# A recommendation tower: last one-hots and tile 3's products in another order, ids spread by products of 128 rows

**Profiler page.** How to read it: one execution, slowest core, us unless ns; L and a number is a source line. 1 busy time by engine, 2 the same in 40 slices (tenths; PEclk the granted TensorE clock), 3 DMA queues, 4 the chain that set the end, 5 groups by cost and what they waited for, 6 DMA issues and landing times.

```text
span 109.4 us, 3633 instructions
## 1 busy us (share of the span) xinstructions
PE 99.4 (91%) x1573; PEld 85.1 (78%) x1573; DVE 61.4 (56%) x122; ACT 52.4 (48%) x98; POOL 67.1 (61%) x71
## 2 busy tenths in 40 slices
PE   3999997999999993999999979999999897779892
PEld 3688775868888893899899876997999796668790
DVE  5499988699999969399805005523123502034222
ACT  6485999079979769407001335441131541133110
POOL 6777878877778778777777777777777500000000
PEclk9999999999999999999999999999999999999999
DMA  1899999997199999521222221221112200000000
GB/s 22 215 349 311 327 358 354 338 313 229 46 210 333 338 245 216 156 61 48 52 52 51 54 54 48 64 61 48 54 48 66 58 8 0 6 6 0 0 0 1
DMA packets 8224, 14.22 MB, mean 130 GB/s; under 512 B 2050, under 2 KB 4590, under 8 KB 8209
## 3 DMA queue, kind: packets, MB, share of 16 engines
q1 hardware_dynamic: 6289, 10.07, 30.4%
q0 software_dynamic: 1920, 3.94, 13.8%
HBM read 14.00 MB, written 0.00 MB: 128 GB/s over the span
## 4 chain that ended last, share of the span: by engine, by line
PE 71%; POOL 10%; DVE 8%; issue 6%; ACT 3%; POOLq 0%; DVEq 0%; ACTq 0%
PE ps L798 12%; PE ps L822 11%; POOL rows L270 9%; PE ps L747 9%; PE ps L750 8%; PE ps L767 7%; PE ps L789 7%; PE ps L771 6%; PE ps L872 5%; PE ps L815 3%; DVE lo L513 3%; PE ps L879 2%; PE ps L810 2%; DVE onehot L531 1%; ACT feat L402 1%
## 5 line engine op out<-in xcount | busy, mean ns | idle before, releaser
L270 POOL DMA_INDIRECT rows<-in_gather_tables,index x60 | 65.4, 1089 | 18.6 <-issue 17.7
L747 PE MATMUL ps<-onehot,hi 128*128 128x512 f32 (+2 forms) x60 | 24.9, 414 | 0.9 <-DVE onehot L531 0.9
L750 PE MATMUL ps<-onehot,lo 128*128 128x512 f32 (+2 forms) x60 | 24.1, 401 | 0.0
L402 ACT ACTIVATE feat<-ps 128x384 f32<-128x384 f32 (+2 forms) x17 | 8.5, 507 | 27.7 <-PE ps L789 27.7
L531 DVE TENSOR_SCALAR onehot<-ids_rep,row_no 128x1024 fp32r<-128x1024 int32 (+2 forms) x29 | 18.4, 682 | 2.9 <-POOLq L275 1.5
L767 PE MATMUL ps<-onehot,hi 128*128 128x256 f32 (+1 forms) x64 | 16.9, 299 | 1.9 <-DVE onehot L547 1.9
L771 PE MATMUL ps<-onehot,lo 128*128 128x256 f32 (+1 forms) x64 | 15.8, 282 | 0.0
L798 PE MATMUL ps<-feat 128*32 128x26 f32 x1024 | 13.5, 194 | 2.4 <-ACT feat L402 1.8
L798 PEld LDWEIGHTS ps<-feat 128*32 128x32 f32 x1024 | 11.3, 110 | 5.3 <-ACT feat L402 2.5
L747 PEld LDWEIGHTS ps<-onehot,hi 128*128 128x128 f32 (+2 forms) x60 | 11.7, 195 | 4.4 <-DVE onehot L531 2.0
L513 DVE TENSOR_TENSOR lo<-raw,hi 128x1024 fp32r<-128x1024 f32 (+3 forms) x15 | 14.2, 967 | 1.4 <-ACT hi L356 1.0
(11 more groups left out here) (53 smaller groups left out, 91.9 us busy)
## 6 DMA issues: line engine op xcount, KB each, us to landing
raw<-in_tbl SPq DMA_DIRECT2D x8, 448.0 KB
ids_rep<-in_ids_oh SPq DMA_DIRECT2D x4, 512.0 KB, 6.5
rows<-in_gather_tables,index POOLq DMA_INDIRECT x60, 3.4
w_pairs_sb<-in_w_pairs SPq DMA_DIRECT2D x1, 702.0 KB
raw<-in_tbl SPq DMA_DIRECT2D x2, 320.0 KB, 4.3
raw<-in_tbl SPq DMA_DIRECT2D x2, 256.0 KB
w_dense_sb<-in_w_dense SPq DMA_DIRECT2D x1, 512.0 KB
w_sb<-in_w SPq DMA_DIRECT2D x1, 512.0 KB
```

The source lines that it names most:

```text
L270: pool.indirect_dma_start(out=rows[:, u % ROW_BUFS, m, :], out_offset=None, in_=gather_tables, in_offset=bass.IndirectOffsetOnAxis(ap=inde ...
L747: nc.tensor.matmul(ps_lookup[g][:, j], hi[0:k, RING_AT[i] + c], matrix, start=(c == 0), stop=False)
L750: last = nc.tensor.matmul(ps_lookup[g][:, j], lo[0:k, RING_AT[i] + c], matrix, start=False, stop=(c == CHUNKS[i] - 1))
```

**Timings so far.**

- median of 3 runs: 112.84 us (110.28 to 113.55)
- the profiled execution: 111.17 us, span 109.4 us, clock 1.0
- TensorE busy: 99.4 us (91% of the span)
- VectorE, ScalarE, GpSimd busy: 61.4, 52.4, 67.1 us
- chain that ended last: PE 71%, POOL 10%, DVE 8%, issue 6%, ACT 3%
- one of the last one-hots (L547, 16 of them): 0.764 us
- low part (L513), high part (L356), mean: 0.967, 0.853 us
- evacuation of a unit (L402): 0.507 us
- slowest waits in total: ACT feat L402 for PE 27.7 us, DVE h L589 for PE 12.3 us

**Computes.**

```python
combined = jnp.concatenate([dense[:, None, :], sparse], axis=1)        # 512 x 27 x 128
interactions = jnp.einsum('bfd,bgd->bfg', combined, combined)
z = jnp.concatenate([dense, interactions[:, iu, ju]], axis=1)          # iu, ju: f < g
h = jnp.concatenate([z, dense], axis=1)                                # 607 columns
h = jnp.maximum(h @ W_top1 + b_top1, 0.0)                              # 512
h = jnp.maximum(h @ W_top2 + b_top2, 0.0)                              # 256
y = h @ W_top3
```

**Modification.** The last two one-hots of the first half move ahead of and between the two last low parts. In tile 3, units 17 and 18 are transposed ahead of the Gram groups that stood before them, units 19 and 20 ahead of the third group, layer 2 of tile 2 is cut in two around the fourth group, and the transposition of the pairs comes ahead of layer 3 of tile 2; ScalarE's and VectorE's lists follow. The ids are spread by products over 128 partitions, the rows from 3 on being zero, and two warm-up products follow them in place of four.

```diff
-        ids_real = sb("ids_real", [SPREAD, B], f32r)
-        select = sb("select", [SPREAD, SPREAD, P], f32r)
+        ids_real = sb("ids_real", [P, B], f32r)
+        select = sb("select", [P, SPREAD, P], f32r)
...
-                nc.scalar.activation(select[:, :, :], ident[0:SPREAD, 0:SPREAD].unsqueeze(2).to_broadcast([SPREAD, SPREAD, P]),
+                nc.scalar.activation(select[:, :, :], ident[:, 0:SPREAD].unsqueeze(2).to_broadcast([P, SPREAD, P]),
...
             unit_evacuate(20)
+            h2_first_half(2)
             pack_tile(3)
-            h2_first_half(2)
...
+            nc.vector.memset(ids_real[:, :].bitcast(f32), 0.0).then_inc(ids_blank, 1)
             dve.wait_ge(row_no_i_ready, 4)
...
-            nc.vector.tensor_copy(ids_real[:, :], ids_rows[:, :]).then_inc(ids_real_ready, 1)
+            dve.wait_ge(ids_blank, 1)
+            nc.vector.tensor_copy(ids_real[0:SPREAD, :], ids_rows[:, :]).then_inc(ids_real_ready, 1)
...
             let_gathers_in(24)
+            last_one_hots(0, 6, 7)
             low_part(9, 0)
             let_gathers_in(25)
+            last_one_hots(0, 7, 8)
             low_part(10, 0)
-            let_gathers_in(26)
-            last_one_hots(0, 6, 8)
             let_gathers_in(27)
             last_one_hots(1, 0, 8)
...
             h2_second_half(2)
+            zt_evacuate(3)
             y_evacuate(2)
-            zt_evacuate(3)
...
-            def layer2(t):
+            def layer2(t, m0=0, m1=M2):
...
-            warm_up(4)
+            warm_up(2)
...
             layer1_second_half(2)
+            unit_transpose(17)
             gram_products(3, 0)
-            unit_transpose(17)
+            unit_transpose(18)
             gram_products(3, 1)
-            unit_transpose(18)
-            gram_products(3, 2)
             unit_transpose(19)
             unit_transpose(20)
+            gram_products(3, 2)
+            layer2(2, 0, 1)
             gram_products(3, 3)
-            layer2(2)
+            layer2(2, 1, 2)
             last_layer1_dense(range(M1))
+            zt_transpose(3)
             layer3(2)
-            zt_transpose(3)
             last_layer1_pairs()
```

More of the change, by code:

```diff
@@ L198, in tower @@
         index_ready, dense_weights_ready = sem("index_ready"), sem("dense_weights_ready")
+        ids_blank = sem("ids_blank")
         ids_real_ready, select_ready, ids_spread, ids_rep_ready = (sem("ids_real_ready"), sem("select_ready"),
@@ L859, in last_layer1_pairs @@
                         last.then_inc(h1a_done, 1)
-            def layer2(t):
+            def layer2(t, m0=0, m1=M2):
                 if t == 0:
                     pe.wait_ge(w23_landed, 48)
[L864 to L867, removed]
+                if m0 == 0:
+                    pe.wait_ge(h1a_out, t + 1)
+                    if t == TILES - 1:
+                        pe.wait_ge(y_out, t)
+                for m in range(m0, m1):
                     for c in range(M1):
```

**Estimate beforehand.** TensorE was taken to bound the kernel nearly everywhere, busy 91% of the span. 112.84 - 1.6 (middle) - 1.9 (tail) + 0.1 (memset) = 109.4 us, leaning to 109.1, range 106.9 to 110.9.

**Outcome.** Run time went down by 2.7%.

The changed kernel takes 107.93 us (107.03 to 108.18, 10 runs) where the kernel before takes 111.41 us (110.25 to 113.55, 10 runs): the ratio is 0.9726, with an interval of 0.9681 to 0.9771. The ratio leaves out runs that lie more than 1.5% above the fastest of their kernel, so it is not the quotient of the two medians. The profiled execution took 108.70 us, more than any of the timed runs, with a span of 106.9 us against 109.4; a second trace further down has one of 105.8.

The account below looks back on a forecast made before the run.

Parts of the forecast that it names:

- Middle: First half's last one-hots: TensorE's wait of 1.89 us shrinks to a stall of about 0.25; gain 1.6 us.
- the sum: Whole kernel: 112.84 less 1.6 and 1.9, plus 0.1, gives 109.4 us.
- Tail: Tile 3's Gram-group waits (0.61, 0.61, 0.57 us) and the pair products' 0.38 get covered; gain 1.9 of 2.17.
- Front: Id spreading and warm-up at the start: about 1 us of TensorE freed, but nothing gained.
- The 0.1 us for the memset: At the start, the memset fills VectorE's idle time at 1.4 us and may push the first gather by 0.1 us.
- The way to slower: At the start, clock rises near 17 us, some 30 products slow; kernel near 114.5 us; chance of over 2% slower 0.04.

**Why the prediction was nearly right, and what it left out.**

The prediction was 109.1 us (106.9 to 110.9) from 112.84, a ratio of 0.967. The measured ratio is 0.9726 (0.9681 to 0.9771) in the first comparison, with 107.93 us against 111.41, and 0.9599 (0.9540 to 0.9657) in a second, with 107.09 against 112.10. The main cause is that TensorE, busy for over 90% of the span, lost two groups of waits: one in the middle for a one-hot (1.89 us) and four in the tail (2.17 us). Beside the kernel with the front put back alone, which took 107.20 us, the kernel with the last one-hots put back alone took 108.95 us at full granted clock, and the one with tile 3's order put back alone 109.04 us. The two parts make 3.6 us of the 3.9 that lie between 107.20 and the 111.10 us of the kernel before at full clock.

**Middle: the sum had 1.6 us gained, with a wait of 0.25 us left.** The mechanism held. Two traces of the changed kernel show the wait at 0.64 and at 0.19 us and tile 0's turn 1.35 and 1.71 us earlier. Putting the one-hots back costs 1.75 us at full clock. What the sum didn't have is that this stretch depends on a near tie between GpSimd and VectorE: where the gather at 35.7 us took 1.48 us instead of 0.94, VectorE, which is held in step with the gathers, came to its low part 0.34 us later.

**What the sum left out: the clock behind the middle wait.** With the one-hots put back, one run of four had a mean granted clock of 0.984 and took 110.88 us in place of 108.95. Its trace shows the clock at half from about 45.3 to 48.7 us, behind the wait that ended at 43.89. The kernel before had 0.984 or 0.985 in 15 of the 22 runs beside the experiments, and their median is 112.3 us, against 111.1 for the seven at full clock. None of 41 runs with the shorter wait had it. So of the 5 us between the medians of the kernel before and the changed one in the second comparison, one is this clock.

**The starting point.** The waits were read from a trace of full clock and 111.17 us, and were taken off a median of 112.84, to which belong runs of 112.84 and 113.55 us, as long as those in which the clock had fallen. Taken off 111.17 the same sum gives 107.8 us. That is most of why the changed kernel came out 1.2 us below the forecast of 109.1. That the ratio fitted is partly luck: the forecast gain of 3.7 us lies between the 3.5 and the 5.0 us of the two pairs of medians, and the latter hold about 1 us of the clock, which the sum didn't count.

**Tail: the sum had 1.9 of 2.17 us gained.** All four waits went, and the packing was covered as forecast, but the step "each evacuation now has a transposition or a Gram group to hide behind" took TensorE's own instruction supply as free.
**Front: nothing gained, 0.1 us lost.** Right as to the gain: near 17.1 us TensorE waits 0.64 to 0.68 us for a one-hot in every kernel, with 128 rows or 3 and with two warm-up products or four, because VectorE and the gathers set that time. The 0.1 us for the memset was not seen: the first gather starts at 3.03 us against 3.08.

**The way to slower: a clock that rises only near 17 us.** It came the other way round. The spacing of the products of 512 columns fell to 0.24 us at 7.1 and 7.5 us in the changed kernel, at 8.8 us before, and at 9.3 us with 3 rows and two warm-up products. None of it reached the end.

What stays open: why the clock fell in 15 of 22 runs of the kernel before and in only one of four with the one-hots put back, and whether it fell at the same place there, as no trace of the kernel before has it. Nor is it known how many of the kernel before's runs in the first comparison had it. What starts the fetch of a block of instructions is open as well.

**What to carry to other kernels.**

On an engine that is busy all the time, price a change by the waits that it removes and not by the work that it speeds up: two warm-up products less and a clock that rose one to two microseconds earlier gave nothing ahead of a wait that another engine sets. Look at the granted clock of every run before you take a median as the starting point: a wait of 1.9 us in the middle of the work cost some runs its length again, at half clock behind it, and the one trace at hand did not show it. When waits between bursts of very short instructions go, look next for rows that stop inside one operation with "issue" as releaser: the instruction supply is then the next limit, and a reordering that puts long instructions ahead of the burst moves that stall, which pays only if they aren't needed as cover later. Two traces of the changed kernel differ by 0.6 us in such a stretch and by 1.1 us in all, so a second one is worth taking before a term is called wrong.

**What the runs showed of the hardware.**

- TensorE can outrun its instructions. Gram groups of 64 pairs of weight load and product pass in 0.68 us; in them TensorE stopped for 0.34, 0.45, 1.00, 1.06 and 1.06 us in five traces, and near 62 us for 0.29 to 0.87 in seven of eight traces, in the kernel before too (0.59). The stop lies at a fixed count of instructions: it moves by four pairs when four pairs are added ahead. In the last Gram group it ends 1.24 to 1.33 us after the end of a packet on the instruction queue, which itself takes 0.93 to 1.44 us. The Trainium skill, "Runtime: NRT & Kernel Launch", section "Instruction fetch mechanics", says that instructions are refilled in blocks of 16 KiB and that crossing a boundary is mostly hidden. The trace agrees on the block (12 packets, 0.20 MB) and, with two such stops for 12 packets, on "mostly"; where the instructions are this short, the crossing is not hidden.
- TensorE's clock can fall behind one wait of 1.87 us and does not in every run. In the trace that shows it TensorE was busy until 42.0 us, waited until 43.89, and was busy again when the granted clock went from 1.00 to 0.50, the lower of its two levels, for some 3.4 us (0.64 in 45 to 46 us, 0.50 in 46 to 48, 0.66 in 48 to 49). Products of 256 columns stood 0.21 us apart there and 0.12 before and after. In the trace of the kernel before, with a wait of 1.89 us, it stayed at 1.00, as in all those with a wait of 0.19 or 0.64 us at this place.
- The clock's first rise shows in the spacing of 512-column products, 0.43 us and then 0.24 or less, while the granted clock reads 1.00 for the whole of that stretch. It came at 6.4 to 7.8 us in five traces with spreading products of 128 rows and at 8.8 to 9.3 in three with those of 3. The Trainium skill, "TensorE: Matmul & The Clock Gate", section "Wait — 56ns, not 53.3ns?", has 426.7 ns for products of 512 columns at the lower level of 1.2 GHz, as the trace does, and 215.7 ns at 2.4 GHz, where the trace has 0.23 us.
- A gather's issue on GpSimd takes 0.94 us or 1.48 at the same place of the same kernel (35.70 and 35.67 us), beside the same work of VectorE.
